# Norm statistics behind a tile's own last addition, projections by head groups, and attention parts written once

### What is the reference?

```python
h = _layernorm(x) * (1 + ca) + sa
x = x + ga * _L0_attn_ref(h, ...)        # softmax(q k^T / sqrt(8)), causal
h = _layernorm(x) * (1 + cb) + sb
x = x + gb * _L0_ffn_ref(h, ...)         # sum over experts of comb[t, e] * (relu(h W1 + b1) W2 + b2)
...                                      # layer 1, with its own modulation
h = _layernorm(x) * (1 + ca) + sa
x = x + ga * _L1_attn_ref(h, ...)        # S = S * exp(gt); S += k (v - k S) beta; o = q S
                                         # o = o * rsqrt(mean(o * o) + 1e-5) * g_norm_weight * silu(h Wg); o @ Wo
h = _layernorm(x) * (1 + cb) + sb
x = x + gb * _L1_ffn_ref(h, ...)         # (gelu(h w1 + b1) w2 + b2) * sum(top-2 weights)
```

### Which lines change?

- Norm in front of the feed-forward of layer 1 (LEAVE): each tile's `bn_stats` runs behind its own last addition, into a tile of its own; the first row maximum of the next sequence stands between the normalisation and the modulation.
- Norm behind the experts: the last two experts signal their output by halves, the second half in another PSUM bank; `bn_stats` of tiles 0 and 1 runs ahead of the last additions of tiles 2 and 3.
- Last tile of the delta net: the query factors are formed ahead of its outputs; heads 8 to 11 are multiplied by the gate ahead of the norm factor and scaled on ScalarE, heads 0 to 7 on VectorE; head groups go in the order 2, 0, 1.
- The output projections of tiles 2 and 3 start at each group of 4 heads.
- Every part of q and k is written to DRAM once, and the loads into the stacks read it three times; the constant rows are loaded by themselves.

```diff
+        def turned(c):
+            return (2, 0, 1) if c + 1 == NT else (0, 1, 2)
...
-        def moe_bank(e):
+        def moe_bank(e, t):
+            if e + 2 >= NE and t > 1:
+                return hid_bank((NE - 2) * HT + e % 2)
             return PS[6 + e % 2]
...
                     def project(c, lot=range(HD)):          # TensorE
                         ps = wo_bank(c)
+                        if c + 2 >= NT:
+                            for i, g in enumerate(turned(c)):
+                                pe.wait_ge(ogt_ready, at(b, ogt_ready, NG * c + i + 1))
+                                for j in range(GH):
+                                    h = GH * g + j
+                                    last = mm(ps[:, 0:D], ogt[:, h, :], wo[:, h, :], start=(i + j == 0), stop=(i == NG - 1 and j == GH - 1))
+                            last.then_inc(wo_ps, 1)
+                            return
...
                     def layer_norm(k, src):                 # VectorE
-                        statistics(b, k, src)
+                        moments(st_out if k == LEAVE else st)
                         normalise(b, k, src)
+                        if k == LEAVE:
+                            row_max(b, 1, 0)
                         modulate(b, k, h_t[:, :], mod_b[:, 2 * min(k, 3):2 * min(k, 3) + 2])
...
+                            if e + 2 < NE and t == 0:
+                                dve.wait_ge(moe_ps, at(b, moe_ps, e + 1))
+                            if e + 2 >= NE and t % 2 == 0:
+                                dve.wait_ge(moe_ps, at(b, moe_ps, NE - 2 + 2 * (e + 2 - NE) + t // 2 + 1))
+                            last = V.scalar_tensor_tensor(xs[:, t, :], moe_bank(e, t)[:, t * D:(t + 1) * D], comb[:, t, e:e + 1],
                                                           xs[:, t, :], ALU.mult, ALU.add)
+                            if e + 1 == NE and t == 1:
+                                last.then_inc(dve_step, 1)
+                                dve.wait_ge(dve_step, step())
+                                V.bn_stats(st[:, 0, :], xs[:, 0, :])
+                                V.bn_stats(st[:, 1, :], xs[:, 1, :])
...
                     def outputs(c):                         # VectorE
+                        if c + 1 == NT:
+                            dve.wait_ge(og_ready, at(b, og_ready, c))
+                            query_factor(c)
...
                     def square(c):                          # VectorE
-                        query_factor(c)
+                        V.tensor_tensor(fac[:, 0, :], fac[:, 0, :], fac[:, 2, :], ALU.mult).then_inc(ot_ready, 1)
+                        dve.wait_ge(gate_ready, at(b, gate_ready, NG * NT))
+                        V.tensor_tensor(ob[:, HS[2], :], ob[:, HS[2], :], gate(c)[:, HS[2], :], ALU.mult).then_inc(dve_step, 1)
+                        dve.wait_ge(dve_step, step())
...
                     def project(c):                         # VectorE
                         V.tensor_tensor(xs[:, c, :], xs[:, c, :], wide_x(c), ALU.add).then_inc(wo_done, 1)
+                        dve.wait_ge(wo_done, at(b, wo_done, c + 1))
+                        last = V.bn_stats(st_out[:, c, :], xs[:, c, :])
...
+                    def scale(c):                           # ScalarE
+                        if c + 1 < NT:
+                            return
+                        act.wait_ge(of_made, at(b, of_made, 1))
+                        for h in range(HD)[HS[2]]:
+                            ins = A.mul(og[:, h, :], ob[:, h, :], fac[:, 1, h:h + 1])
+                        ins.then_inc(on_scaled, 1)
...
             def enter_parts(b, ahead):                      # SyncE
-                of_q = stack_rows[0][0:KS].rearrange("(n r d) h t -> n r h d t", n=PARTS, r=PARTS)
-                of_k = stack_rows[1][0:KS].rearrange("(r n d) h t -> n r h d t", n=PARTS, r=PARTS)
-                for i, rows in enumerate((of_q, of_k)):
-                    for n in range(PARTS):
-                        sp.wait_ge(qk_parts, at(b, qk_parts, PARTS * i + n + 1, ahead))
-                        for r in range(PARTS):
-                            sp.dma_start(rows[n, r], qkp[:, i, n, :]).then_inc(parts_out[i], 16)
...
+                def write(i, n):
+                    sp.wait_ge(qk_parts, at(b, qk_parts, PARTS * i + n + 1, ahead))
+                    sp.dma_start(part_rows[i][n].rearrange("d h t -> h d t"), qkp[:, i, n, :]).then_inc(parts_out[i], 16)
...
+                def load_queries(half, n):
+                    hs, rows = heads_of(half), PARTS * DA
+                    sp.dma_start(q_stack[rows * n:rows * (n + 1), hs, :],
+                                 q_parts[n, :, hs, :].unsqueeze(0).to_broadcast([PARTS, DA, HA // 2, T])).then_inc(stacks_in[half], 16)
+
+                def load_keys(half):
+                    hs = heads_of(half)
+                    every = k_parts.rearrange("n d h t -> (n d) h t")[:, hs, :]
+                    sp.dma_start(k_stack[0:KS, hs, :], every.unsqueeze(0).to_broadcast([PARTS, PARTS * DA, HA // 2, T])).then_inc(stacks_in[half], 16)
...
-                for i in range(2):
-                    for stack, source, out in zip((q_stack, k_stack), stack_rows, parts_out):
-                        if i == 0:
-                            sp.wait_ge(out, at(b, out, IN_ROW[out.name], ahead))
-                        hs = slice(8 * i, 8 * i + 8)
-                        sp.dma_start(stack[:, hs, :], source[:, hs, :]).then_inc(stacks_in[i], 16)
+                load_spare(0)
+                write(1, 0)
+                sp.wait_ge(parts_out[0], at(b, parts_out[0], IN_ROW[parts_out[0].name], ahead))
+                for n in range(PARTS):
+                    load_queries(0, n)
+                write(1, 1)
+                load_spare(1)
+                write(1, 2)
+                for n in range(PARTS):
+                    load_queries(1, n)
+                sp.wait_ge(parts_out[1], at(b, parts_out[1], IN_ROW[parts_out[1].name], ahead))
+                load_keys(0)
+                load_keys(1)
```

More of the change, by code:

```diff
@@ L20 @@
     "x_in": 16, "b2_gated": 1, "bp_gated": 1, "wp_gated": 1, "w2_gated": 1, "x_biased": 1, "w_in": 32, "wc_in": 64, "gates_in": 16, "v_pads": 1, "xin_free": 1, "x_done": 1, "out_sent": 16,
-    "ln_var": 4, "ln_rstd": 4, "ln_xn": 8, "ln_ps": 8, "h_ready": 8, "dve_step": 164, "act_step": 21, "pool_step": 0,
-    "qk_ps": 2, "qk_f": 2, "qk_parts": 6, "rest_made": 4, "v_ps": 1, "v_ready": 1, "parts_out_q": 144, "parts_out_k": 144, "stacks_in_low": 32, "stacks_in_high": 32, "s_ps": 22,
+    "ln_var": 4, "ln_rstd": 4, "ln_xn": 8, "ln_ps": 8, "h_ready": 8, "dve_step": 165, "act_step": 21, "pool_step": 0,
+    "qk_ps": 2, "qk_f": 2, "qk_parts": 6, "rest_made": 4, "v_ps": 1, "v_ready": 1, "parts_out_q": 48, "parts_out_k": 48, "stacks_in_low": 96, "stacks_in_high": 96, "s_ps": 22,
     "s_max": 22, "m_parts": 2, "m_ps": 2, "m_sb": 2, "m_out": 32, "m_in_0": 16, "m_in_1": 16, "st_ps": 48,
@@ L25 @@
     "top_d": 1, "top_e": 1, "comb_ready": 1, "ct_ps": 1, "ct_sb": 1, "b2_ps": 1, "hid_ps": 16, "hid_sb": 16,
-    "moe_ps": 8, "moe_acc": 8, "gb_ps": 1, "gb_z": 1, "gb_e": 1, "gk_ready": 1, "z_ps": 20, "tap0": 20, "taps": 20, "taps_added": 20,
+    "moe_ps": 10, "moe_acc": 8, "gb_ps": 1, "gb_z": 1, "gb_e": 1, "gk_ready": 1, "z_ps": 20, "tap0": 20, "taps": 20, "taps_added": 20,
     "qkv_t": 20, "vt_ps": 8, "v_tok": 8, "vd_ps": 4, "vd_ready": 4, "gm_ready": 4, "small_ps": 1, "kt_ps": 8, "qt_ps": 8, "dec_ready": 1,
@@ L32 @@
     "o_ready": 12, "su_ps": 6, "sd_ready": 2, "s_ready": 6, "gt_ps": 12, "gate_ready": 12, "osq_ready": 6,
-    "ot_ready": 4, "of_ready": 4, "on_ready": 3, "og_ready": 3, "og_ps": 12, "ogt_ready": 12, "wo_ps": 4,
+    "ot_ready": 4, "of_ready": 4, "on_ready": 2, "on_scaled": 1, "of_made": 1, "og_ready": 3, "og_ps": 12, "ogt_ready": 12, "wo_ps": 4,
     "wo_done": 4, "rt_ps": 1, "rt_d": 1, "rt_e": 1, "rt_ready": 1, "f_ps": 4, "f_sb": 4, "f2_ps": 1,
@@ L155, in adaln_two_layers @@
         st = sb("st", [P, NT, 6])
+        st_out = sb("st_out", [P, NT, 6])
         mv = sb("mv", [P, 3, NT])
@@ L258, in adaln_two_layers @@
         idx = sb("idx", [P, NT, 8], U32)
+        part_rows = [dram(n, [PARTS, DA, HA, T], BF16) for n in ("q_parts", "k_parts")]
         stack_rows = [dram(n, [P, HA, T], BF16) for n in ("q_rows", "k_rows")]
@@ L311, in adaln_two_layers @@
             "ks_ps", "r_ready", "qs_ps", "qse_ready", "yd_ps", "dl_ready", "pd_ps", "o_ready", "su_ps", "sd_ready", "s_ready")]
-        gt_ps, gate_ready, osq_ready, ot_ready, of_ready, on_ready, og_ready, og_ps, ogt_ready, wo_ps, wo_done = [
-            sig(n) for n in ("gt_ps", "gate_ready", "osq_ready", "ot_ready", "of_ready", "on_ready", "og_ready", "og_ps",
+        gt_ps, gate_ready, osq_ready, ot_ready, of_ready, on_ready, on_scaled, of_made, og_ready, og_ps, ogt_ready, wo_ps, wo_done = [
```

(94 more changed lines are left out.)

### What did one profiled run look like?

How to read it: one execution, slowest core, us unless ns; L and a number is a source line. 1 busy time by engine, 2 the same in 40 slices (tenths; PEclk the granted TensorE clock), 3 DMA queues, 4 the chain that set the end, 5 groups by cost and what they waited for, 6 DMA issues and landing times.

```text
span 2621.3 us, 63954 instructions
## 1 busy us (share of the span) xinstructions
PE 2350.2 (90%) x23763; PEld 1625.5 (62%) x23763; DVE 1694.2 (65%) x4218; ACT 1397.1 (53%) x3001; POOL 845.0 (32%) x589
## 2 busy tenths in 40 slices
PE   3899988999898998989979899898988999889998
PEld 2456865568554776548745587455774567655685
DVE  2557764677637777377764776557764677656776
ACT  0466444764447554485543855447444574446644
POOL 3136121452205422064301642125321262213621
PEclk8999999999999999999999999999999999999999
DMA  8301132011310103101130012301132011320113
GB/s 261 119 1 21 19 102 83 4 20 17 111 74 4 26 11 110 74 9 21 29 130 37 13 20 64 123 5 19 19 104 83 1 20 19 103 83 1 23 17 106
DMA packets 226953, 137.98 MB, mean 53 GB/s; under 512 B 173567, under 2 KB 209799, under 8 KB 219431
## 3 DMA queue, kind: packets, MB, share of 16 engines
q1 hardware_dynamic: 208870, 125.48, 16.8%
q10 hardware_dynamic: 17780, 8.39, 1.1%
HBM read 95.10 MB, written 38.71 MB: 51 GB/s over the span
## 4 chain that ended last, share of the span: by engine, by line
PE 57%; ACT 17%; DVE 8%; issue 7%; DMA 6%; SPq 3%; POOL 1%; ACTq 1%; DVEq 0%; POOLq 0%
PE bank L947 9%; PE bank L717 4%; PE bank L522 4%; PE bank L708 3%; PE bank L639 3%; PE bank L1050 3%; ACT arena L1702 3%; ACT arena L1703 3%; PE bank L842 2%; DVE mx L1214 2%; ACT vq L1710 2%; PE bank L619 2%; PE bank L562 2%; PE bank L971 2%; PE bank L1071 2%
## 5 line engine op out<-in xcount | busy, mean ns | idle before, releaser
L1350 DVE SCALAR_TENSOR_TENSOR arena<-bank,conv,arena 128x510 f32<-128x510 f32 x320 | 237.1, 747 | 44.8 <-ACT arena L1703 26.8
L1998 POOL TENSOR_TENSOR arena<-upto,gk 128x1536 f32<-128x1536 f32 x32 | 88.1, 2753 | 452.9 <-DVE beta L1343 452.9
L1214 DVE TENSOR_REDUCE mx<-bank 128x2 f32<-128x768 f32 (+3 forms) x187 | 201.3, 1123 | 46.8 <-PE bank L563 45.6
L1990 POOL TENSOR_TENSOR arena<-arena 128x511 f32<-128x511 f32 x160 | 201.8, 1272 | 56.0 <-DVE arena L1350 56.0
L522 PE MATMUL bank<-mask_k,ident_bf 128*128 128x512 bf16 x824 | 211.2, 388 | 0.0
L1666 ACT ACTIVATE arena<-bank 128x384 f32<-128x384 f32 (+1 forms) x384 | 168.6, 547 | 46.9 <-PE bank L624 46.8
L779 PE MATMUL bank<-h_pad,arena 128*128 128x512 f32 x320 | 165.6, 615 | 28.5 <-DVE arena L1350 21.7
L562 PE MATMUL bank<-vq 128*128 128x512 bf16 (+3 forms) x544 | 121.2, 308 | 49.1 <-issue 21.4
L1687 ACT ACTIVATE arena<-bank,b1e 128x512 f32<-128x512 f32 x128 | 87.8, 686 | 116.8 <-PE bank L708 111.7
L1316 DVE SCALAR_TENSOR_TENSOR xs<-bank,comb,xs 128x128 f32<-128x128 f32 x256 | 72.1, 344 | 114.8 <-PE bank L717 114.2
L717 PEld LDWEIGHTS bank<-arena 128*128 128x128 f32 x1024 | 122.5, 192 | 23.1 <-issue 22.9
(11 more groups left out here) (307 smaller groups left out, 5784.7 us busy)
## 6 DMA issues: line engine op xcount, KB each, us to landing
vq<-q_rows SPq DMA_DIRECT2D x18, 1024.0 KB, 7.9
vq<-k_rows SPq DMA_DIRECT2D x18, 1024.0 KB, 10.9
arena<-w_bounce SPq DMA_DIRECT2D x16, 1024.0 KB, 6.0
q_rows<-qkp SPq DMA_DIRECT2D x81, 128.0 KB, 2.4
k_rows<-qkp SPq DMA_DIRECT2D x81, 128.0 KB, 2.4
arena<-wv_rows SPq DMA_DIRECT2D x8, 768.0 KB, 10.2
ogt<-wv_rows SPq DMA_DIRECT2D x8, 768.0 KB, 11.6
t_bounce<-blk_tx SPq DMA_DIRECT2D x32, 192.0 KB, 2.1
```

The source lines that it names most:

```text
L1214: V.reduce_max(dst, unit_scores(u), AX.X).then_inc(s_max, 1)
L1350: ins = V.scalar_tensor_tensor(a[:, k:T], ps[:, 0:T - k], conv[:, n, 3 - k:4 - k], a[:, k:T], ALU.mult, ALU.add)
L1990: G.tensor_tensor(acc[:, n % 4, 1:T], acc[:, n % 4, 1:T], second(n)[:, 0:T - 1], ALU.add).then_inc(taps_added, 1)
```

### How long did it take before?

| | us |
|---|---|
| median of 3 runs | 2632.04 |
| the profiled execution's own time | 2622.98 |
| span of its profile | 2621.3 |
| TensorE busy (matmul) | 2350.2 |
| VectorE busy | 1694.2 |
| ScalarE busy | 1397.1 |
| GpSimd busy | 845.0 |

### Did it help?

New time over old: 1.0594, so slower.

| | before | after |
|---|---|---|
| median, us | 2625.32 (4 runs, 2618.06 to 2632.81) | 2782.56 (4 runs, 2773.51 to 2787.04) |
| span of the profiled execution, us | 2621.3 | 2771.6 |
| TensorE busy, us | 2350.2 | 2351.2 |
| mean granted TensorE clock | 0.984 | 0.954 |
| bytes by DMA, MB | 137.98 | 123.83 |

The kernel became slower: ratio 1.0594, 95% interval 1.0546 to 1.0643. TensorE does the same work and the DMAs move fewer bytes; the time went into a wait.

What follows compares the result with a forecast made beforehand. It took one long chain over eight sequences as the bound, mostly at hand-overs: 4.6 us there and 0.9 us at the experts' end, 5.5 us per sequence, 44 us; 2632 less 44 gives 2588 us, range 2560 to 2620 us.

Steps and rivals of the forecast that it cites:

- The keys land at about 1321 us: Stacks at the hand-over: three writes for nine and earlier query loads bring the keys at about 1321 us; 0.7 us taken off.
- The way to the other side: Key loads on fewer DMA engines land 15 us after issue, at 1331 us; about 2672 us, chance of slower 0.04.
- 5.3 us less in the chain of the hand-over: Hand-over between sequences: operations taken out of the chain save 5.3 us per sequence if nothing else binds, 4.6 us left.
- a third of the scaling: Hand-over: a third of the 3.24 us scaling goes to ScalarE, saving about 1.0 us.
- two thirds of the projection: Hand-over: of 24 projection matmuls in 2.94 us, only 8 stay behind the last copy, saving about 1.9 us.
- The query factors: Hand-over: the 0.61 us operation and two short ones leave the path, saving about 0.8 us.
- The statistics: Hand-over: of 0.87 us of statistics one tile in four is left, saving 0.6 us.
- That a shorter chain shortens the span: Whole kernel, mostly hand-overs: engines wait for each other in turn, so what leaves the chain shortens the span; 44 us.
- The row maximum that was moved: Hand-over: one of two row maxima (2.35 us) moves into a VectorE gap, saving about 1.0 us, some lost again.
- 0.9 us at the end of the experts: End of the experts: last additions and half the statistics run under the last products' second half, saving 0.9 us.

### Why was the prediction wrong?

The main cause of the slowdown is the shape of the new loads of q and k parts, which read each row three times. With the repetition as their slowest dimension, of size 3, they ran on 3 of 16 DMA engines: 80 GB/s, 0.19 of the engines busy, where the loads before ran at 364 GB/s on 0.95. The first score of the next sequence came 34.8 us after GpSimd began the first key part, in place of 17.9 us: 17 us at each of eight hand-overs, 136 us, and 22 us more ahead of the loop, where it came at 84.9 us and not at 62.8 us; together about the loss of 157 us. With only the order of the rows changed, so that none of these loads has a slowest dimension of 3, the kernel took 2675.2 us in place of 2782.6 us. With the writes and loads of before put back and all the rest of the change kept it took 2621.3 us against 2623.1 us. The Trainium skill states the rule, on the page "DMA: Bandwidth & Descriptors" under "Why a DMA increments its semaphore by 16 and not by 1": a DMA takes the largest number of engines, up to 16, that divides the slowest dimensions of both its sides. By that rule 3 and 24 or 72 give 3, and 24 and 72 give 12; the traces agree, with 0.19 x 16 = 3.0 engines busy and, with the repetition inside, 0.71 x 16 = 11.4, close to 12.

- *The keys land at about 1321 us, 4 us earlier than before, since three writes stand for nine.* This is the step that failed. It counted the writes that were saved and put nothing in for loads that run slower. Counted from the same first key part the keys came at about 1342 us (1307.4 and 34.8 us), 17 us later than before. The writes were issued earlier, but the last one landed after 13.8 us, behind query loads that had 3 engines to run on, and the key load behind it took 14.7 us. With all key writes ahead of all loads, in one run, the writes landed in 2.3 us and the key load took 27.1 us: the three engines had 2.36 MB to carry in any order.
- *The way to the other side: loads on fewer engines, 15 us for the key load, 2672 us, at a chance of 0.04.* The mechanism was right, and the load took 14.7 us. That this number came out was partly luck: at 80 GB/s the first key load's 0.59 MB are 7.4 us, and the rest went, by the rates of the trace, to query loads of the second eight heads still ahead of it. The term left out was the write: priced at the speed of before while the loads ahead of it were slow as well. With 11 us more for it each hand-over loses 16 us (6 and 11, less 0.9), 129 us in all, and with the 22 us ahead of the loop 151 us, of 157 us measured. And a shape that no row of before had shown deserved a larger chance.
- *5.3 us less in the chain of the hand-over, of which 4.6 us stay.* The chain did get shorter, by less. From the start of the scaling by norm and gate to the read of the output projection it went from 7.6 to 5.7 us, 1.9 us and not the 2.9 us that a third of the scaling (1.0) and two thirds of the projection (1.9) were to give: the three groups of eight products still take 2.9 us in a row from the first copy on, so taking a third off the scaling and two thirds off the projection counts one overlap twice. The query factors gave 0.4 us and not 0.8, as another operation now stands right behind the reduction, where it takes 0.64 us; the one that left took 0.61 us there. The statistics gave their 0.6 us.
- *That a shorter chain shortens the span.* It did not, as the key rows set the time of the first scores, and had done so before: there TensorE already waited 1.2 to 1.7 us for them at seven of the eight hand-overs. With the writes and loads of before put back and the shorter chain kept, TensorE waited 2.8 to 4.2 us for them, and in the hand-over that was read they came 18.1 us after the first key part was begun (17.9 us before). The row maximum that was moved gave 0.8 us (from the norm's transposes to the reduction of the router's output 2.8 us in place of 3.6), but from the first score to that reduction it took 6.6 us in place of 5.6. After the idle stretch the granted clock was 0.50, the 1.2 GHz level, and the first scores took 0.61 us in place of 0.40, so that the transposes behind them came 1.8 us later. Both are read from the traces; no run took the wait for the keys away altogether.
- *0.9 us at the end of the experts.* About 0.5 us: from the last expert product to the first product behind the norm it went from 5.7 to 5.2 us. The last additions begin 0.2 us late, behind the statistics of the first two tiles, and the transposes now wait for 18 warm-up products, as many as stood there with the longer chain.

What the change of shape left of the loss, 52 us, was for the most part the place in the queue: with that shape and the loads of the second eight heads put behind the first key load as well, the kernel took 2627.5 us against 2624.9 us. That is the time of before, with 14 MB less to move, and no gain: the write still took 6.8 us to land behind the loads of the first eight heads.

### What carries over to other kernels?

A DMA that repeats rows should carry the repetition as an inner dimension: look at the slowest dimension of both sides before counting bytes, as a 3 there left 13 of the 16 engines idle here. A small write on the critical path should not be issued behind large loads on the same queue, and loads that are wanted later belong behind the one that is wanted first. Before a chain is shortened, find what else its end waits for: here TensorE waited for the key rows already, by 1.2 to 1.7 us, so that nothing was to be had without them.

### What did the runs show of the hardware?

- A DMA can wait for loads that were issued ahead of it: a 128 KB write landed after 2.3 us with no load ahead of it, and after 13.8 us behind query loads on three engines. Two key loads of 0.59 MB each, issued together on these engines, did not land together: the first took 14.7 us, and behind it the engines moved 77 GB/s for 6.5 us more, 0.50 MB, most of the second.
- The rate of a busy engine depended on the shape: 27 GB/s each with 3 engines, but 168 GB/s in all on 11.4 busy engines, 15 GB/s each, with the repetition inside. Whether the cause is the 72 rows that they write or that one engine now reads the same row three times was not tried.
- The granted TensorE clock was 0.50 (1.2 GHz) behind an idle stretch of 4 us, with the writes and loads of before, as well as behind one of 20 us, in the kernel after.
